# First sequence of an attention and feed-forward kernel: start, layer-norm scales and column loads put in another order

## The diff under test

In the start: ten 128-column matmuls of ones run on TensorE before the inputs come; ScalarE takes the square roots ahead of the first weight rounding, and VectorE normalises ahead of the first weight remainder. The sum over `beta` and the value weights is now scaled by ScalarE and added by GpSimd (three additions instead of four scalings and three additions). The values of tile 1 come ahead of the transposes of tiles 2 and 3, and the last key product with `beta` and the value one come behind these. Tile 2 gets banks 4 and 5, in which it was transposed, so that it needs none of the banks of tiles 0 and 1; the first two up-projections now wait until VectorE has read them.

In the chunks: the third and fourth accumulation, the weight combinations and their rounding each move one chunk or so later. The statistics and scales of the second sequence come one chunk earlier on VectorE, and their root ahead of other work on ScalarE. The last two raw down weights go to two other tiles, so that the four `xz` slots come free sooner; the columns of the second sequence are loaded in the order 2, 3, 0, 1, each when its slot's last sign is taken, without the stores of signs between them.

The diff, cut to its core:

```diff
+WARM = 10
+FIRST_COLS = (2, 3, 0, 1)
...
+        def raw_sign(n):
+            if n < 2 * H - 2:
+                return xz[:, n % SIGN_SLOTS, :]
+            return (turned if n == 2 * H - 2 else acc_r)[:].rearrange("p a i -> p (a i)")
+        def first_bank(r, j):
+            return banks[(0, 2, 4, 0)[r] + j]
...
@@ sync
-            for n in range(K):
+            for n in range(K - 1):
                 late_piece(n)
-            for c in range(RING):
-                up_raw(c)
+            up_raw(0)
+            up_raw(1)
+            late_piece(K - 1)
+            up_raw(2)
+            up_raw(3)
...
-                if c == 2 * RING - 1:
+                if c == 2 * RING:
                     raw_quarter(0, 3)
-                if c == 2 * RING:
                     load_rows(0)
-                if KEEP <= c:
-                    raw_quarter(1, c - KEEP)
+                if c == KEEP:
+                    raw_quarter(1, 0)
+                if c == KEEP + 2:
+                    raw_quarter(1, 1)
+                if c == KEEP + 3:
+                    raw_quarter(1, 2)
+                    raw_quarter(1, 3)
...
-                    sp.wait_ge(up_signed, H)
-                    for k in range(K):
-                        if k:
-                            sp.wait_ge(down_signed, KEEP + k + 1)
+                    for k in FIRST_COLS:
+                        signed(up_piece(H - 1) - 2 + (k + 2) % 4)
                         sp.dma_start(xz[:, k, :], x_cols[1, k]).then_inc(x1_in[k], 16)
-                        if k:
-                            keep_down(RING + 2 * k - 2)
-                            keep_down(RING + 2 * k - 1)
-                    keep_down(KEEP - 2)
+                    for c in range(RING, KEEP - 1):
+                        keep_down(c)
...
@@ gpsimd
+            def add_beta_v(n):
+                pool.wait_ge(beta_v_set, n + 1)
+                if n > 1:
+                    pool.wait_ge(beta_v_summed, n - 1)
+                nc.gpsimd.tensor_tensor(beta_v[0], beta_v[0], beta_v[n], ALU.add).then_inc(beta_v_summed, 1)
...
@@ scalar
+            def beta_value(n):
+                act.wait_ge(v_piece_in[n], 16)
+                nc.scalar.activation(beta_v[n], v_raw[n], ACT.Copy, scale=beta_c[:, n:n + 1]).then_inc(beta_v_set, 1)
...
+                    if not last and c == (7 if first else 9):
+                        roots(b + 3, slice(0, R))
...
-                    if first and 3 <= c < 7:
-                        weights_hi(0, c - 3)
-                    if first and c == 8:
+                    if first and 4 <= c < 8:
+                        weights_hi(0, c - 4)
+                    if first and c == 9:
                         scaled_value(1)
-                    if first and 10 <= c < 12:
-                        weights_hi(1, 2 * (c - 10))
-                        weights_hi(1, 2 * (c - 10) + 1)
-                    if not last and c == (8 if first else 9):
-                        roots(b + 3, slice(0, R))
+                    if first and 11 <= c < 15:
+                        weights_hi(1, c - 11)
...
+            roots(1, slice(0, 2))
             piece(0)
             piece(1)
-            roots(1, slice(0, 2))
             piece(2)
+            transposed_hi(0, banks[4])
             piece(3)
-            transposed_hi(0, banks[4])
             transposed_hi(1, banks[5])
             for n in range(K, 2 * K):
                 piece(n)
+                beta_value(n - K)
...
@@ vector
-                    if c == (0 if first else 1):
-                        accumulate(base, b, R - 1)
-                    if c == (1 if first else 2):
+                    if c == 1:
+                        accumulate(base, b, 3)
+                    if c == 2:
                         combine(base, b)
...
-                    if first and c == 11:
-                        weights_lo(1, 0)
-                        weights_lo(1, 1)
-                    if first and 12 <= c < 14:
-                        weights_lo(1, c - 10)
+                    if first and 10 <= c < 12:
+                        weight_quarter(1, 2 * (c - 10))
+                        weight_quarter(1, 2 * (c - 10) + 1)
+                    if first and 12 <= c:
+                        weights_lo(1, c - 12)
...
-                        if c == stats_at + 3:
+                        if c == stats_at + (2 if first else 3):
                             scales(base, b + 3, slice(0, R))
...
             first_stats((0, 1))
-            piece(0)
             scales(0, 1, slice(0, 2))
             normalise(0)
             normalise(1)
+            piece(0)
+            transposed_lo(0, banks[4])
             piece(1)
             piece(2)
-            transposed_lo(0, banks[4])
             piece(3)
...
@@ tensor
                     keys_values(0, 0)
                     keys_values(1, 0)
                     keys_values(0, 1)
+                    keys_values(1, 1)
+                    late_transposes()
+                    beta_key(3)
                     beta_value()
-                    late_transposes()
-                    keys_values(1, 1)
...
+            pe.wait_ge(consts_set, 4)
+            for n in range(WARM):
+                mm(banks[7][:, 0:P], ones, ones, start=True, stop=True)
             pe.wait_ge(gains_in, 3 * 16)
             beta_key(0)
             beta_key(1)
...
             beta_key(2)
-            beta_key(3)
```

More of the change, by code:

```diff
@@ L173, in attention_ffn_kernel @@
         beta_prod = dscale_bc[:]
-        beta_sum = [full[:, 1, :], bout_bc[:]]
+        beta_sum = bout_bc[:]
+        beta_v = [full[:, 1, :], kvb[:, 1, 0, :], kvb[:, 1, 1, :], part[:]]
         beta_bc = full[:, 0, :].rearrange("p (k j) -> p k j", k=K)
@@ L194, in attention_ffn_kernel @@
         sign_in = [sem(f"sign_in{i}") for i in range(SIGN_SLOTS)]
+        last_sign_in = [sem(f"last_sign_in{i}") for i in range(2)]
         up_in = [sem(f"up_in{i}") for i in range(RING)]
@@ L206, in attention_ffn_kernel @@
         beta_summed = sem("beta_summed")
+        beta_v_set = sem("beta_v_set")
+        beta_v_summed = sem("beta_v_summed")
         beta_v_mm = sem("beta_v_mm")
@@ L288, in raw_free @@
                     sp.wait_ge(t_mm, n + 1)
+                elif n < 2 * H - 2:
+                    signed(n - RING)
                 else:
-                    signed(n - RING)
+                    sp.wait_ge(roots_due, 3)
             def signed(n):
@@ L307, in up_raw @@
                 raw_free(n)
-                sp.dma_start(xz[:, n % SIGN_SLOTS, :], up[c]).then_inc(sign_in[n % SIGN_SLOTS], 16)
+                sp.dma_start(raw_sign(n), up[c]).then_inc(sign_in[n % SIGN_SLOTS], 16)
             def down_raw(c):
@@ L312, in down_raw @@
                 raw_free(n)
-                sp.dma_start(xz[:, n % SIGN_SLOTS, :], down[c]).then_inc(sign_in[n % SIGN_SLOTS], 16)
+                sp.dma_start(raw_sign(n), down[c]).then_inc(sign_in[n % SIGN_SLOTS] if c < H - 2 else last_sign_in[c - (H - 2)], 16)
             def keep_up(c):
@@ L330, in raw_quarter @@
                     sp.wait_ge(acc_set, 1)
+                else:
+                    sp.wait_ge(beta_v_summed, K - 1)
                 src = (w_in[0, half], w_in[1, half], w_in[1, 2 + half], w_in[0, 2 + half])[i]
@@ L480, in late_split @@
                 if n < K:
-                    pool.wait_ge(beta_summed, K + (n + 1))
+                    pool.wait_ge(beta_summed, n + 1)
                     pool.wait_ge(split_step, n + 1)
@@ L485, in late_split, with sum_beta_q @@
                 nc.gpsimd.tensor_tensor(lo, raw, hi.bitcast(F32), ALU.subtract).then_inc(wq_set if n < K else wout_set, 1)
-            def sum_beta(part, n):
-                arrived, raw = (v_piece_in[n], v_raw[n]) if part == 0 else (piece_in[n], res[:, n, :])
-                pool.wait_ge(arrived, 16 * (part + 1))
+            def add_beta_v(n):
[3 more added lines that the diff above has]
+                nc.gpsimd.tensor_tensor(beta_v[0], beta_v[0], beta_v[n], ALU.add).then_inc(beta_v_summed, 1)
+            def sum_beta_q(n):
+                raw = res[:, n, :]
+                pool.wait_ge(piece_in[n], 16 * 2)
                 if n == 0:
-                    nc.gpsimd.tensor_scalar(beta_sum[part], raw, beta_c[:, 0:1], 1.0, ALU.mult,
+                    nc.gpsimd.tensor_scalar(beta_sum, raw, beta_c[:, 0:1], 1.0, ALU.mult,
                                             ALU.mult).then_inc(beta_summed, 1)
                 else:
-                    pool.wait_ge(beta_summed, part * K + n)
+                    pool.wait_ge(beta_summed, n)
                     link(nc.gpsimd.tensor_scalar(beta_prod, raw, beta_c[:, n:n + 1], 1.0, ALU.mult, ALU.mult))
-                    nc.gpsimd.tensor_tensor(beta_sum[part], beta_sum[part], beta_prod, ALU.add).then_inc(beta_summed, 1)
+                    nc.gpsimd.tensor_tensor(beta_sum, beta_sum, beta_prod, ALU.add).then_inc(beta_summed, 1)
             def turn(b, n, first):
@@ L542, in _ @@
```

(86 more changed lines are left out.)

## What the kernel has to compute

```python
# x: 8 sequences of 512 rows x 512 features
xn = layernorm(x)
# attention branch, on xn
z = layernorm(xn) * gamma + beta
q, k, v = split(z @ W_in + b_in)
k, v = rotary(k), rotary(v)
a = 0.5 * sum_rows(k / |k| * v / |v|) + 0.5
attn = (a[:, None, :] * q) @ W_out + b_out + xn
# feed-forward branch, on xn, with signs of the weights
hidden = relu((xn @ sign(up).T) * up_scale)          # 2048 hidden features
ffn = (hidden @ sign(down).T) * down_scale * output_scale
out = x + attn + ffn
```

## The kernel as it stood

| what | value |
| --- | --- |
| median of 3 runs | 831.93 us (831.38 to 832.16) |
| the profiled execution's own time | 831.92 us |
| its span in the trace | 830.1 us |
| PE (TensorE matmul) busy | 813.7 us, 98% |
| DVE (VectorE) busy | 589.8 us, 71% |
| ACT (ScalarE) busy | 319.4 us, 38% |
| POOL (GpSimd) busy | 158.3 us, 19% |
| chain that ended last | PE 91%, DVE 6%, DMA 2%, ACT 1%, issue 1%, SPq 1% |

### Profiler output for the unedited kernel

One profiled execution on the slowest core, in us unless ns is written; L12 is line 12 of the kernel. 1 busy time (PEld: TensorE's weight loads), 2 busy tenths in 40 slices (PEclk: granted clock), 3 DMA queues, 4 the chain that ended last, 5 costly groups with the idle time before them and its releaser, 6 DMA issues.

```text
span 830.1 us, 11678 instructions
## 1 busy us (share of the span) xinstructions
PE 813.7 (98%) x3598; PEld 667.1 (80%) x3598; DVE 589.8 (71%) x1077; ACT 319.4 (38%) x601; POOL 158.3 (19%) x170
## 2 busy tenths in 40 slices
PE   6999899999999999999999999999999999999998
PEld 4788678888888888888888888888888888888886
DVE  7897897757776686866859568694686856777423
ACT  3576441432434324433324334143341533424332
POOL 5369032201121020300204002130021300121000
DMA  7688934455136541365332652425514455114511
GB/s 282 206 287 288 319 144 153 135 169 168 49 121 179 161 133 61 115 190 166 99 139 63 190 168 72 152 77 189 172 42 152 123 169 175 44 71 128 143 35 51
DMA packets 65590, 119.94 MB, mean 144 GB/s; under 512 B 8224, under 2 KB 8352, under 8 KB 65568
## 3 DMA queue, kind: packets, MB, share of 16 engines
q1 hardware_dynamic: 65568, 119.67, 45.1%
HBM read 102.84 MB, written 16.81 MB: 144 GB/s over the span
## 4 chain that ended last, share of the span: by engine, by line
PE 91%; DVE 6%; DMA 2%; ACT 1%; issue 1%; SPq 1%; ACTq 0%; DVEq 0%
PE bank L1272 14%; PE bank L1273 13%; PE bank L1286 13%; PE bank L1287 13%; PE bank L1157 7%; PE bank L1159 7%; PE bank L1158 7%; PE bank L1212 5%; PE bank L1214 5%; PE bank L1213 5%; DVE win_lo L829 1%; PE bank L1294 1%; DMA xz<-in_x_cols 1%; DVE xz L811 1%; DMA row_scales<-nxt 1%
## 5 line engine op out<-in xcount | busy, mean ns | idle before, releaser
L1272 PE MATMUL bank<-zt_hi,up_ring 128*128 128x512 f32 x512 | 200.2, 391 | 0.0
L1273 PE MATMUL bank<-zt_lo,up_ring 128*128 128x512 f32 x512 | 199.4, 389 | 0.0
L1286 PE MATMUL bank<-down_ring,hid_hi 128*128 128x512 f32 x480 | 187.2, 390 | 2.2 <-DVE hid_lo L971 2.1
L1287 PE MATMUL bank<-down_ring,hid_lo 128*128 128x512 f32 x480 | 186.9, 389 | 0.0
L971 DVE TENSOR_TENSOR hid_lo<-full,hid_hi 128x512 fp32r<-128x512 f32 x128 | 96.1, 755 | 118.6 <-ACT hid_hi L650 118.4
L649 ACT ACTIVATE full<-bank,uscale_c 128x512 f32<-128x512 f32 x128 | 88.0, 688 | 225.9 <-PE bank L1273 223.1
L1272 PEld LDWEIGHTS bank<-zt_hi,up_ring 128*128 128x128 f32 x512 | 96.2, 188 | 19.8
L1273 PEld LDWEIGHTS bank<-zt_lo,up_ring 128*128 128x128 f32 x512 | 96.1, 188 | 19.8
L1286 PEld LDWEIGHTS bank<-down_ring,hid_hi 128*128 128x128 f32 x480 | 90.1, 188 | 23.1 <-DVE hid_lo L971 4.6
L1287 PEld LDWEIGHTS bank<-down_ring,hid_lo 128*128 128x128 f32 x480 | 90.1, 188 | 18.5
L636 ACT ACTIVATE junk<-kvb 128x512 bf16<-128x512 f32 x64 | 40.4, 631 | 163.5 <-DVE kvb L851 157.7
(11 more groups left out here) (165 smaller groups left out, 1342.0 us busy)
## 6 DMA issues: line engine op xcount, KB each, us to landing
up_ring<-sign_store SPq DMA_DIRECT2D x112, 256.0 KB, 2.6
down_ring<-sign_store SPq DMA_DIRECT2D x112, 256.0 KB, 2.6
res<-in_x SPq DMA_DIRECT2D x8, 1024.0 KB, 7.2
out<-res SPq DMA_DIRECT2D x32, 256.0 KB, 2.0
xz<-in_x_cols SPq DMA_DIRECT2D x6, 1024.0 KB, 5.4
xz<-in_up SPq DMA_DIRECT2D x16, 256.0 KB, 4.0
xz<-in_down SPq DMA_DIRECT2D x16, 256.0 KB, 4.8
sign_store<-up_ring SPq DMA_DIRECT2D x16, 256.0 KB, 5.5
```

What stands on the lines that cost most here:

```text
L1272: mm(bank[:], sign[:, k, :], zt_hi[:, k, :], start=(k == 0), stop=False)
L1273: last = mm(bank[:], sign[:, k, :], zt_lo[:, k, :], start=False, stop=(k == K - 1))
L1286: mm(banks[r][:], hid_hi[:, c % HID_SLOTS, s], sign, start=(c == 0), stop=False)
L1287: last = mm(banks[r][:], hid_lo[:, c % HID_SLOTS, s], sign, start=False, stop=(c == H - 1))
```

## Measured

About level: a run takes 0.31% more time than it did.

The changed kernel took 834.17 us (median of 10 runs, 833.1 to 837.82) against 832.04 us before (10 runs, 831.06 to 833.29): a ratio of 1.0031, with an interval of 1.0019 to 1.0043. It is about 2 us slower, where 826.0 us was forecast. The profiled execution of it took 833.25 us, 0.9 us less than the median, with a span of 831.4 us (830.1 before); PE is busy for 818.1 us instead of 813.7.

A forecast was written before the change was run, and what follows sets the result against it. TensorE was taken to bound the kernel, with only its idle time in the first sequence and work before its first key product to win. The sum was 831.9 - 3 - 3 = about 826 us, range 823.4 to 829.4 us.

The forecast's parts named there:

- the start gain 3 us: First sequence's start: up to 4 us from earlier first key product and less idling around late transposes, counted as 3.
- The brake that I had named: Start: raw weights come by a DMA queue whose third load moves little; ScalarE waits, so 3 of 4 us counted.
- both waits ahead of the columns: 80.00 to 120.77 us: ScalarE's 3.72 us for a raw quarter and VectorE's 3.24 us for columns should both go.
- 3 of the 4.3 us: TensorE's idle time from 80.00 to 120.77 us: 4.3 us, of which 3 was counted as gained.
- the two weight remainders: Chunks from 12 on: two more remainders fall there, so only 3 of 4.3 us of idle time was counted.
- the two terms, 3 and 3 us: Gains of 3 us at the start and 3 us from 80.00 to 120.77 us, both subtracted from 831.9 us.

## Looking back

### Why the prediction was wrong

The main cause of the outcome: the time of this program is set where VectorE starts to normalise the columns of the second sequence, and by the work behind that: from there VectorE has no further wait up to the low parts of the output product, for which TensorE waits. The change brought the columns hardly sooner (their loads went out at 86.15 instead of 86.72 us) and put two more weight remainders, 1.2 us, behind the first of them. In the kernel before the second sequence starts 35.6 us after the first column's normalisation. In six traces of the changed kernel and its variants in which the remainders kept their new place and the clock did not fall behind that point it is 36.8 us, in the two where it fell there 37.9; with the remainders alone put ahead of the columns again it is 35.6 us, and the kernel took 1.0013 of the time before instead of 1.0031. Timed beside it on the same chip the changed kernel took 1.0022 (1.0008 to 1.0036, against 1.0002 to 1.0024), so it is the distance in the traces that shows this cause; the times agree with it but would not show it alone. From the start of the second sequence to the end all traces need 702.4 us within 0.1.

- The prediction had the start gain 3 us and carried them to the end. The first half was right in size: the first key product came 3.3 us earlier (13.79 to 10.50 us; 10.7 was forecast). The step that failed is that this lead reaches the chunks. The first down product came at 44.57 instead of 45.08 us. The chain of the four row tiles on VectorE, GpSimd and ScalarE, which had waited for TensorE before, became the slower one, and it began 1.53 us later (27.41 instead of 25.88 us), because the low parts of tiles 2 and 3 on VectorE and the late transposes on TensorE had been put ahead of the biases. The brake that I had named, raw weights on the DMA queue, was not what held the first down product: ScalarE waited for no transfer between 24 and 45 us. This reading rests on the two traces; with the biases and the reads of tile 0 put back in front, the chain began at 25.12 us, but TensorE waited 2.69 us for tile 2 instead and the first down product came at 45.93 us, so that run did not confirm it.

- It had both waits ahead of the columns go (ScalarE's for a raw weight quarter, VectorE's for the columns themselves), and 3 of the 4.3 us of TensorE's idle time behind 80 us with them; only 0.4 us of it went. The step that failed is that scales which are ready earlier bring the columns earlier. The roots did come free of the raw quarter, and the scales were ready 5 us earlier (74.06 instead of 79.01 us). I did not follow them into the queue: their store stood behind the last raw weights (81.00 instead of 82.08 us), then came a round trip of 4.8 us, and the column loads stood behind that (86.15 instead of 86.72 us). VectorE's wait shrank from 3.24 to 1.69 us in one trace and was 4.08 us in another of the same kernel. With the store and the spread moved ahead in the queue the kernel took 1.0011 of the time before; with TensorE's idle stretches filled as well, 1.0006 (0.9997 to 1.0015), VectorE had no wait for the columns in the trace, and the second sequence started at 126.51 us.

- It did name the two weight remainders (low parts of weights, made by VectorE) that move into the last chunks, but only as a discount on idle time. They lie on the chain that ends last and count in full: two at 0.6 us each, the 1.2 us of the distance.

- It added the two terms, 3 and 3 us. They could not add up. The second sequence starts at a fixed distance from the first normalisation, which waits for the columns (in all traces but that with the round trip moved and the stretches filled), so what the start gains counts only if it moves their arrival.

- The falls of TensorE's clock were not foreseen. In the trace of the changed kernel the granted clock was 0.66 from 117.5 to 122.5 us, behind an idle stretch of 1.82 us, and the distance to the second sequence was 1.1 us longer than without. So a fall there costs 1.1 us in that execution. A fall behind the first down product seems to cost more: in a second trace of the changed kernel the clock was 0.62 and 0.70 from 45 to 50 us, the scales were ready at 76.85 instead of 74.06 us, and the first normalisation came at 94.45 instead of 91.17 us. With the round trip moved ahead in the queue it was 92.65 us in a trace with a fall there and 89.73 us in one without. These are single executions, so that the fall causes the delay is not shown. The falls are not the main cause: with both long idle stretches filled the mean granted clock was 1.0 in 11 of 12 runs, and the kernel still took 1.0031 of the time before.

What stays open: 1.2 us of the 2.1 us are accounted for. Where the clock did not fall in the output product, the median before, less 702.4 and 35.6 us and the 1.8 us between a time and its span, leaves 92.2 us for the first normalisation; that of the changed kernel, less 702.4, 36.8 and 1.8 us, leaves 93.2 us, about 1 us later, although its first trace has one 0.9 us earlier (91.17 against 92.09 us) and its second one 2.4 us later (94.45). With the stretches filled and the clock at 1.0 the times still spread from 832.3 to 836.4 us. What makes the columns land early in one execution and late in the next was not settled: a fall of the clock is one candidate, a late start another (in the trace with the remainders put back the clock did not fall, but the first key product came at 12.12 instead of 10.50 us, and the first normalisation at 94.53 us); that moving the round trip forward removes about 0.002 to 0.0025 of the ratio is measured.

### What to carry to other kernels

Find the one event that later work keeps a fixed distance from (here the first normalisation of the next columns), and judge each moved instruction by the side of it on which it lands: 1.2 us of cheap work moved behind it made that distance 1.2 us longer. When data are ready earlier, follow them to the program order of the queue that carries them, since a store that waits for its turn gives back what the producer gained. And when one engine of a chain is made quicker, look for the next chain in the same stretch before counting the gain.

### What the runs showed of the hardware

TensorE's granted clock fell to half (1.2 instead of 2.4 GHz) for some microseconds behind idle stretches of 1.8 to 2.7 us, in some executions and not in others: the wait of 2.07 to 2.09 us ahead of the first down product was followed by a fall in four traces and by none in two, the wait of 1.82 to 1.87 us in the output product by a fall in two and by none in three, and no trace shows one behind a wait of 1.3 us. The kernel before, whose trace has no longer wait than 1.32 us behind its first key product, still had a mean granted clock of 0.997 or 0.998 in five of 23 runs; what the falls followed there is not shown. In the stretch of 117.5 to 122.5 us the fall left 14 matmuls where 20 ran before. Nine plus eight products of no use, put into the waits, kept the clock at 1.00. The Trainium skill, in "TensorE: Matmul & The Clock Gate", section "Part 1: The HAM clock gate", says that the array's clock has these two states and that activity releases the lower one; the traces agree, with 512-column products every 0.23 us at the upper level and every 0.43 us at the lower.
